# Rows of maxima issued from ScalarE's queue, first self-attention stacks loaded ahead of the last stores, dense weights loaded from unit 4 on

## The chip, the cores and the metric

The kernel runs on one core of a Trainium2 chip, as one launch. The metric is the device time of that launch in microseconds (us). The clock of TensorE is told as the granted share of full speed: 1.00 is the upper of its two levels (2.4 GHz), 0.50 the lower (1.2 GHz).

## What is computed

A transformer layer with two experts per matrix (chosen per token by a mask), followed by a memory layer; 2 batches of 512 tokens, 512 features, 16 heads:

```
x     = rms_norm(h) ; q,k,v = where(vm, x@v_qkv, x@l_qkv) ; q,k = rotary(q,k)
ctx   = softmax(causal(q k^T / sqrt(32))) v                      # self-attention, head size 32
h     = h + where(vm, ctx@v_dense, ctx@l_dense)
cq    = rms_norm(h) @ cq_w ; ck,cv = enc @ ckv_w                 # 1024 encoder rows
h     = h + softmax(cq ck^T / sqrt(16)) cv @ cdense_w            # cross-attention, head size 16
h     = h + where(vm, v_mlp, l_mlp)(rms_norm(h))                 # silu(gate) * up, down; 1376 wide
out   = memory layer: attention over W_mem-projected context, gated by W_gate, rms_norm
```

All of it is float32; a product is made of three passes over high and low parts of its operands.

## The kernel before

The five engines run instruction lists written out by hand, and semaphores order them. SyncE (SP) issues nearly all DMAs from its own queue, in program order: a wait in that list holds up every DMA behind it. ScalarE (ACT) evicts from PSUM and makes the exponentials, VectorE (DVE) makes maxima and low parts, GpSimd (POOL) splits weights into high and low parts, TensorE (PE) multiplies.

**Self-attention** is 16 units (`UNITS`) of two heads of one batch. A unit's operands are *stacks* in SBUF: `q_self`, `k_self`, `v_self`, six slots (`SLOTS`), loaded by `load_self(u)` with seven DMAs from scratch tensors in HBM (`q_scr`, `k_scr`, `v_scr`), into which the projections before were stored (`store_rotated`, four DMAs for the last k tile and the last q tile). `load_self(u)` for u of 6 and above first waits until unit u-6 has its result ("PV") in PSUM.

PE works through `self_attention_steps()`, four steps a unit. One step x holds, in this order: two score products S of unit x//4 (L693, L695; DVE takes row maxima from them, L1545), two transposed score products of the unit `lead` steps earlier (L707, L709; here called T, exponentials on ACT, L1204), the value products of the step before (L721, here V), and once a unit the transposes of the maxima (`max_rows`, L743) and of the result (`turn_back`, L733).

T needs the row maxima as two more rows of `q_self`, so that the product comes out with the maximum subtracted. These **rows of maxima** make a round trip: DVE writes `max_parts`; PE turns them (L743) into a PSUM bank; ACT copies four partitions of 512 numbers to `stage_hi` (`rows_of_maxima`, L1177), which frees the bank; SP issues two small DMAs from `stage_hi` into `q_self` (`store_rows`, L2069 for self, L2073 for cross); PE's first T of the unit waits for `rows_in`. `lead` is 9 steps, `max_rows` of unit u stands at step 4u+5, its first T at step 4u+9.

`stage_hi` is also the staging buffer of the last stores, so that ACT's first rows wait until these have landed. SP's list at the start of self-attention is: `load_self(0)` and `(1)` between the projections, then `load_self(2)`, `(3)`, the stores of the last k and q tile, a wait until they have landed, `load_self(4)`, and then for each u: one eighth of the dense weights (u below 8), `store_rows(u)`, `load_self(5)` at u = 0 and `load_self(u+5)` at u from 1 to 10. At u = 10 SP also waits until POOL has split the dense weights, and loads `cq_w` and a row of norm weights.

S products, `max_rows` and `turn_back` share four PSUM banks in turn, T has three.

**Cross-attention** has 16 units again, eight steps each, with `max_rows` four steps ahead of the unit's first T, as before and after. Here T (L783, exponentials L1226), `max_rows` and `turn_back` (L811) share three banks in turn, so that every T waits for the exponential of three places earlier. SP's list for each u: `store_rows(u)`, the loads of unit u+5, and at u = 2 the first weights of the feed-forward (`load_ff(0)`, 2.3 MB) and a row of norm weights.

Of the kernel before, what the change touches and what calls it, by code (L numbers as in the profile page):

```python
# [14 lines left out]
P = 128  # L15
# [51 lines left out]
def raw32(ap):  # L67

    return ap.bitcast(F32)


def self_attention_steps():

    rows_lag, values_lag = 2, 1
    lead = TB + 5
# [64 lines left out]
def xattn_kernel(nc, x, ctx_in, pos, tt, ln_in_w, ln_attn_w, ln_cross_w, v_qkv, l_qkv, v_dense, l_dense,  # L140
# [46 lines left out]
    with ctx:  # L187
# [89 lines left out]
        for kind in ("self", "cross"):  # L277
            q_stacks[kind] = [sb_at(f"q_{kind}{s}", [P, 2, L], F32R, area_a + 8 * s * KB) for s in range(SLOTS)]
            k_stacks[kind] = [sb_at(f"k_{kind}{s}", [P, 2, L], F32R, area_a + (8 * s + 4) * KB) for s in range(SLOTS)]
            v_stacks[kind] = [sb_at(f"v_{kind}{s}", [P, 512], F32, v_at[s]) for s in range(SLOTS)]  # L280
        probs = sb_at("probs", [P, 4, 2, L], F32, area_b)
# [772 lines left out]
        def _(act):  # L1054
# [108 lines left out]
            def rows_of_maxima(kind, u):  # L1163
                acc = wait_filled(act, (kind, "max_rows", u))
                v = u + (0 if kind == "self" else UNITS)
                if v == 0:

                    for i in range(2):
                        act.wait_ge(stage_out[i], 32 * ((stage_no[("rotT", "q", T - 1)] + 1) // 2))
# [3 lines left out]
                if v >= 2:  # L1173

                    slot, use = slot_of[("self" if v - 2 < UNITS else "cross", (v - 2) % UNITS)]
                    act.wait_ge(rows_in[slot], 32 * (use + 1))
                free(act.activation(stage_hi[0:4, v % 2, :], acc[0:4, :], ACT.Copy), (kind, "max_rows", u))  # L1177
# [753 lines left out]
        def _(sp):  # L1931
# [124 lines left out]
            for c, t in ROTATED[-2:]:  # L2056
                store_rotated(c, t)
            stored(("rotT", "q", T - 1))
            for i in range(2):
                sp.wait_ge(v_out[i], 16 * (T // 2))  # L2060

            def store_rows(kind, u):

                wait_emptied(sp, (kind, "max_rows", u))
                v = u + (0 if kind == "self" else UNITS)
                for part in range(2):
                    slot = slot_of[(kind, u)][0]
                    if kind == "self":
                        sp.dma_start(raw32(q_stacks[kind][slot][ONES + part:ONES + part + 1, :, :]),  # L2069
                                     raw32(stage_hi[2 * part:2 * part + 2, v % 2, :])).then_inc(rows_in[slot], 16)  # L2070
                    else:
                        row = GROUPS[part] + CROWS
                        sp.dma_start(raw32(q_stacks[kind][slot][row:row + 2, :, :]),  # L2073
                                     raw32(stage_hi[0:4, v % 2, :])).then_inc(rows_in[slot], 16)


            load_self(4)
            for u in range(UNITS):
                if u < 2 * KH:

# [108 lines left out]
```

## Time and profile before

| | |
|---|---|
| median of 3 runs | 1079.55 us (1073.98 to 1090.95) |
| the profiled execution's own time | 1070.36 us |
| its span, first to last instruction | 1068.5 us |
| PE busy | 951.8 us, 89% of the span |
| DVE, ACT, POOL busy | 526.3, 421.9, 176.8 us |
| mean granted TensorE clock | 0.935 |

The profile is of one execution, whose time lies below the three runs. An engine's busy time says how long it had an instruction in hand; DMA-issuing instructions aren't counted in it. In a timeline, a row is: start, duration, engine, line, operation, destination and sources, count of merged instructions, and in brackets the idle time before it and what ended that.

### The profile page before, as it was taken

The numbers are of one execution on the slowest core, as the hardware profiler recorded it, in microseconds if no ns is written. First come the engines' busy times: TensorE is split into PE (matmuls) and PEld (weight loads), VectorE is DVE, ScalarE is ACT, GpSimd is POOL, SyncE is SP. The second block draws the span as 40 slices with busy tenths as digits, with TensorE's granted clock in tenths as the row PEclk, the third lists the DMA queues.
The fourth block names the chain that finished last, engine by engine and source line by source line (L and its number), as shares of the span: only waits on it lengthen the run. The fifth ranks groups of instructions, "written<-read, shape, count | busy, mean of one in ns | idle before, by whom it ended". The sixth has DMA issues, their size and how long they took to land. (4 is left out here: it accounts for less than half of the span.)

```text
span 1068.5 us, 14286 instructions
## 1 busy us (share of the span) xinstructions
PE 951.8 (89%) x5092; PEld 678.5 (64%) x5092; DVE 526.3 (49%) x831; ACT 421.9 (39%) x836; POOL 176.8 (17%) x190
## 2 busy tenths in 40 slices
PE   6668996999999969899999979999999877889996
PEld 5547884555556733334443369999998775667775
DVE  4236555355543467678887262222233444445543
ACT  3353220444444216577777742121213232333331
POOL 2446431005122110220000022121103000000000
PEclk9879996899999967899999989999999998799998
DMA  9834378565409141533320050102022231010000
GB/s 326 286 130 139 119 217 207 130 155 142 110 2 169 40 128 42 156 75 93 78 59 3 2 178 1 52 1 90 1 89 66 76 121 43 1 40 10 20 20 30
DMA packets 90152, 97.46 MB, mean 91 GB/s; under 512 B 22920, under 2 KB 60884, under 8 KB 90068
## 3 DMA queue, kind: packets, MB, share of 16 engines
q1 hardware_dynamic: 89888, 96.23, 31.8%
q8 instruction: 52, 0.85, 0.4%
q14 instruction: 32, 0.26, 0.1%
q0 software_dynamic: 128, 0.10, 0.0%
q10 hardware_dynamic: 52, 0.01, 0.0%
HBM read 70.76 MB, written 25.17 MB: 90 GB/s over the span
## 5 line engine op out<-in xcount | busy, mean ns | idle before, releaser
L1578 DVE TENSOR_REDUCE row_max<-pair 128x1 f32<-128x1024 f32 x128 | 153.6, 1221 | 38.0 <-PE pair L773 34.9
L1226 ACT ACTIVATE cprobs<-work 128x512 f32<-128x512 f32 x174 | 97.1, 595 | 38.3 <-PE work L783 37.7
L551 PE MATMUL pair<-ff_hi,actT_hi 128*128 128x384 f32 (+1 forms) x280 | 97.4, 348 | 7.2 <-PEq L935 7.2
L552 PE MATMUL pair<-ff_lo,actT_hi 128*128 128x384 f32 (+1 forms) x280 | 97.0, 346 | 0.0
L553 PE MATMUL pair<-ff_hi,actT_lo 128*128 128x384 f32 (+1 forms) x280 | 96.9, 346 | 0.0
L1265 ACT ACTIVATE silu_g<-pair 128x384 f32<-128x384 f32 (+1 forms) x40 | 18.3, 458 | 191.3 <-PE pair L553 191.3
L1646 DVE TENSOR_TENSOR hid<-pair,silu_g 128x384 f32<-128x384 f32 (+1 forms) x40 | 20.6, 516 | 142.8 <-ACT silu_g L1265 142.8
L1204 ACT ACTIVATE probs<-pair 128x512 f32<-128x512 f32 (+3 forms) x128 | 49.8, 435 | 83.1 <-PE pair L709 82.9
L783 PE MATMUL work<-q_cross,k_cross 50*128 50x512 f32 x174 | 64.3, 441 | 10.0 <-ACT cprobs L1226 5.6
L773 PE MATMUL pair<-k_cross,q_cross 48*128 48x512 f32 x256 | 67.2, 520 | 5.3 <-DVE row_max L1578 4.2
L799 PE MATMUL acc<-cprobs,v_cross 128*32 128x512 f32 x512 | 71.5, 631 | 0.1
L773 PEld LDWEIGHTS pair<-k_cross,q_cross 48*128 48x128 f32 x256 | 26.1, 201 | 69.2 <-issue 55.2
L1821 POOL TENSOR_TENSOR ff_lo<-ff_raw,ff_hi 128x1536 fp32r<-128x1536 f32 (+3 forms) x13 | 38.5, 2958 | 146.1 <-ACT ff_hi L1088 146.1
L551 PEld LDWEIGHTS pair<-ff_hi,actT_hi 128*128 128x128 f32 x280 | 53.5, 191 | 10.1 <-issue 8.4
L1226 ACT ACTIVATE cprobs<-acc 128x512 f32<-128x512 f32 x82 | 49.1, 598 | 21.8 <-PE acc L783 21.1
L552 PEld LDWEIGHTS pair<-ff_lo,actT_hi 128*128 128x128 f32 x280 | 53.4, 191 | 1.9
L553 PEld LDWEIGHTS pair<-ff_hi,actT_lo 128*128 128x128 f32 x280 | 53.5, 191 | 0.7
L707 PE MATMUL pair<-q_self,k_self 98*128 98x256 f32 (+2 forms) x128 | 46.6, 422 | 4.9 <-DMA q_self<-stage_hi 4.9
L721 PE MATMUL acc<-probs,v_self 128*64 128x512 f32 (+3 forms) x256 | 50.5, 475 | 0.2 <-ACT xs L1183 0.2
L551 PE MATMUL acc<-ff_hi,hidT_hi 128*128 128x512 f32 x110 | 46.3, 421 | 1.9 <-DVE hidT_lo L1666 1.3
L783 PEld LDWEIGHTS work<-q_cross,k_cross 50*128 50x128 f32 x174 | 29.6, 196 | 26.3 <-ACT cprobs L1226 16.1
L1545 DVE TENSOR_REDUCE row_max<-work 128x1 f32<-128x128 f32 (+2 forms) x64 | 30.5, 491 | 31.2 <-PE work L695 29.4
(333 smaller groups left out, 2130.2 us busy)
## 6 DMA issues: line engine op xcount, KB each, us to landing
q_self<-q_scr SPq DMA_DIRECT2D x48, 128.0 KB, 3.0
k_self<-k_scr SPq DMA_DIRECT2D x48, 128.0 KB, 3.2
cv_scr<-cv_tile SPq DMA_DIRECT2D x8, 512.0 KB, 9.1
v_scr<-v_tile SPq DMA_DIRECT2D x8, 512.0 KB, 3.6
v_self<-v_scr SPq DMA_DIRECT2D x16, 256.0 KB, 3.8
k_cross<-ck_scr SPq DMA_DIRECT2D x32, 128.0 KB, 2.9
v_cross<-cv_scr SPq DMA_DIRECT2D x16, 256.0 KB, 3.8
q_cross<-cq_scr SPq DMA_DIRECT2D x32, 128.0 KB, 3.4
```

Source lines behind the costliest of these rows:

```text
L551: pe.matmul(acc, s_hi, m_hi, start=first, stop=False)
L552: pe.matmul(acc, s_hi, m_lo, start=False, stop=False)
L553: return pe.matmul(acc, s_lo, m_hi, start=False, stop=last)
L707: pe.matmul(acc[:, first:L], ks[0:ONES + 2, j, r * P:(r + 1) * P], qs[0:ONES + 2, j, first:L], start=True, stop=True)
L721: mm = pe.matmul(acc[j * 64:(j + 1) * 64, r * P:L], vs[:, (2 * r + j) * 64:(2 * r + j + 1) * 64], probs[:, n % 4, j, r * P:L], start=(r == ...
L773: mm = pe.matmul(acc[:, h, :], qs[g:g + CROWS, j, i * P:(i + 1) * P], ks[g:g + CROWS, j, :], start=True, stop=True)
L783: mm = pe.matmul(acc[:, :], ks[g:g + CROWS + 2, j, c * P:(c + 1) * P], qs[g:g + CROWS + 2, j, :], start=True, stop=True)
L799: mm = pe.matmul(acc[(2 * j + h) * 32:(2 * j + h + 1) * 32, :], vs[:, block_no * 32:(block_no + 1) * 32], cross_prob(u, 2 * r + j, h), sta ...
L1204: free(act.activation(probs[:, n % 4, j, r * P:L], acc[:, r * P:L], ACT.Exp, scale=scale), ("self", "T", u, r, j))
L1226: free(act.activation(cross_prob(u, r, h), acc[:, :], ACT.Exp, scale=scale), ("cross", "T", u, r, h))
L1578: free(dve.tensor_reduce(row_max[:, u % 2, i, j:j + 1], acc[:, :, :].rearrange("p a b -> p (a b)"), AX, ALU.max, negate=True), product)
L1821: pool.tensor_tensor(lo, raw, hi.bitcast(F32), ALU.subtract).then_inc(weights_ready[s], 1)
```

## The change

ACT, having copied a unit's rows of maxima and waited until that copy is done, issues the two small DMAs itself, for self- and cross-attention; SP's `store_rows` is gone. In self-attention the rows get a buffer of their own (`self_rows`, in the place of `mixed`, whose last readers are waited for through `rotated`), no longer `stage_hi`. The step list's `lead` is one step shorter: the first T of unit u stands at step 4u+8. SP's list becomes: `load_self(2)`, the last k store, `load_self(3)`, the last q store, `load_self(4)`, `(5)`, then for each u an eighth of the dense weights (u from 4 to 11) and `load_self(u+5)`; the wait for the last stores comes at u = 3, ahead of the first unit of batch 1; the wait for the split dense weights and the loads of `cq_w` and norm weights come at u = 15.

```diff
 def self_attention_steps():
-    lead = TB + 5
+    lead = TB + 4
...
+        self_rows = sb_at("self_rows", [P, 2, L], F32R, area_d + 32 * KB)
...
             def rows_of_maxima(kind, u):
-                acc = wait_filled(act, (kind, "max_rows", u))
+                product = (kind, "max_rows", u)
+                acc = wait_filled(act, product)
                 v = u + (0 if kind == "self" else UNITS)
                 if v == 0:
-                    for i in range(2):
-                        act.wait_ge(stage_out[i], 32 * ((stage_no[("rotT", "q", T - 1)] + 1) // 2))
+                    act.wait_ge(rotated, 2 * T)
...
                 if v >= 2:
-                    slot, use = slot_of[("self" if v - 2 < UNITS else "cross", (v - 2) % UNITS)]
-                    act.wait_ge(rows_in[slot], 32 * (use + 1))
-                free(act.activation(stage_hi[0:4, v % 2, :], acc[0:4, :], ACT.Copy), (kind, "max_rows", u))
+                    before = slot_of[("self" if v - 2 < UNITS else "cross", (v - 2) % UNITS)]
+                    act.wait_ge(rows_in[before[0]], 32 * (before[1] + 1))
+                rows = (self_rows if kind == "self" else stage_hi)[:, v % 2, :]
+                free(act.activation(rows[0:4, :], acc[0:4, :], ACT.Copy), product)
+                wait_emptied(act, product)
+                slot = slot_of[(kind, u)][0]
+                qs = q_stacks[kind][slot]
+                for part in range(2):
+                    if kind == "self":
+                        dst, src = qs[ONES + part:ONES + part + 1, :, :], rows[2 * part:2 * part + 2, :]
+                    else:
+                        dst, src = qs[GROUPS[part] + CROWS:GROUPS[part] + CROWS + 2, :, :], rows[0:4, :]
+                    act.dma_start(raw32(dst), raw32(src)).then_inc(rows_in[slot], 16)
...
             for u in range(2, TB):
                 load_self(u)
-            for c, t in ROTATED[-2:]:
-                store_rotated(c, t)
-            stored(("rotT", "q", T - 1))
-            for i in range(2):
-                sp.wait_ge(v_out[i], 16 * (T // 2))
-
-            def store_rows(kind, u):
...
-            load_self(4)
+                store_rotated(*ROTATED[u - TB])
+            load_self(TB)
+            load_self(TB + 1)
+
             for u in range(UNITS):
-                if u < 2 * KH:
-                    e, k = divmod(u, KH)
+                if TB <= u < TB + 2 * KH:
+                    e, k = divmod(u - TB, KH)
                     sp.dma_start(w_raw["dense"][:, e, k, :], dense_w[e][k * P:(k + 1) * P, :]).then_inc(raw_in[0], 16)
-                store_rows("self", u)
-                if u == 0:
-                    load_self(5)
                 if 1 <= u < UNITS - SLOTS + 1:
+                    if u + SLOTS - 1 == PAIRS:
+                        stored(("rotT", "q", T - 1))
+                        for i in range(2):
+                            sp.wait_ge(v_out[i], 16 * (T // 2))
                     load_self(u + SLOTS - 1)
-                if u == 10:
+                if u == UNITS - 1:
                     wait_weights(sp, "dense")
                     sp.dma_start(cq_raw[:, :, :], rows(cq_w)).then_inc(small_w_in, 16)
...
             for u in range(UNITS):
-                store_rows("cross", u)
                 if 1 <= u < UNITS - SLOTS + 1:
```

## Rows read from the trace of the kernel before

**Rows 1.** Busy time by stretch: start:end, length, PE, PEld, DVE, ACT, POOL, clock, DMA share, GB/s.

```profile
176.00:188.00 12.00, 5.03 (x19) 3.17 (x17) 4.48 (x11) 0.59 (x1) 0.00 (x0) 0.50 0.95 237
...
200.00:240.00 40.00, 40.00 (x260) 23.23 (x261) 19.80 (x53) 19.17 (x48) 0.00 (x0) 1.00 0.63 155
...
288.00:297.00 9.00, 7.85 (x31) 3.86 (x29) 2.33 (x7) 3.36 (x6) 5.59 (x5) 0.64 0.17 56
```

**Rows 2.** Timeline of PE, start of self-attention.

```profile
175.55 1.06 PE L743 MATMUL work<-ident,max_parts 128*4 128x128 f32 x4
...
181.32 0.79 PE L693 MATMUL work<-k_self,q_self 96*128 96x512 f32 x1 [3.35 <-ACT stage_hi L1177]
...
182.91 0.67 PE L693 MATMUL work<-k_self,q_self 96*128 96x384 f32 x1
...
188.10 0.80 PE L707 MATMUL pair<-q_self,k_self 98*128 98x512 f32 x1 [3.72 <-DMA q_self<-stage_hi]
```

**Rows 3.** Timeline of ACT, the first rows of maxima and those of unit 11.

```profile
180.68 0.59 ACT L1177 ACTIVATE stage_hi<-work 4x512 fp32r<-4x512 f32 x1 [8.16 <-DMA q_scr<-stage_lo]
...
282.22 0.57 ACT L1177 ACTIVATE stage_hi<-work 4x512 fp32r<-4x512 f32 x1
```

**Rows 4.** Timeline of SP's queue in self-attention: last store, rows of units 0 and 11.

```profile
174.87 1.90 SPq L1974 DMA_DIRECT2D q_scr<-stage_lo  x1
...
184.37 1.30 SPq L2069 DMA_DIRECT2D q_self<-stage_hi  x2
...
285.72 1.18 SPq L2069 DMA_DIRECT2D q_self<-stage_hi  x2
```

**Rows 5.** Timeline of PE, units 9 to 11 of self-attention.

```profile
276.55 0.87 PE L721 MATMUL acc<-probs,v_self 128*64 128x384 f32 x4
...
281.34 0.60 PE L743 MATMUL work<-ident,max_parts 128*4 128x128 f32 x4
...
283.93 0.44 PE L693 MATMUL work<-k_self,q_self 96*128 96x384 f32 x1
...
285.22 0.87 PE L721 MATMUL acc<-probs,v_self 128*64 128x384 f32 x4
...
290.15 0.55 PE L707 MATMUL pair<-q_self,k_self 98*128 98x512 f32 x1 [1.15 <-DMA q_self<-stage_hi]
...
298.32 0.87 PE L721 MATMUL acc<-probs,v_self 128*64 128x384 f32 x4
```

**Rows 6.** Timeline of ACT in cross-attention: rows of units 3, 4 and 5.

```profile
436.61 0.57 ACT L1177 ACTIVATE stage_hi<-acc 4x512 fp32r<-4x512 f32 x1
437.08 1.05 ACT L1226 ACTIVATE cprobs<-work 128x512 f32<-128x512 f32 x2
...
457.68 0.57 ACT L1177 ACTIVATE stage_hi<-acc 4x512 fp32r<-4x512 f32 x1
...
470.27 0.57 ACT L1177 ACTIVATE stage_hi<-acc 4x512 fp32r<-4x512 f32 x1
```

**Rows 7.** Timeline of PE in cross-attention, around unit 3's rows.

```profile
438.86 1.10 PE L811 MATMUL work<-add_halves,xs 128*128 128x64 f32 x8
...
446.43 0.79 PE L783 MATMUL work<-q_cross,k_cross 50*128 50x512 f32 x1 [4.36 <-DMA q_cross<-stage_hi]
```

**Rows 8.** Instructions of line 2073: count, duration (ns) least/median/most, first and last start.

```profile
L2073 SPq DMA_DIRECT2D q_cross<-stage_hi x32: 597/615/689, 399.4 to 599.1; - x32
```

**Rows 9.** Timeline of ACT at the start: a DMA that ACT's own queue issues.

```profile
1.57 0.28 ACTq L1095 DMA_DIRECT2D tt_next<-in_mask_BxS_ik_dram  x1
```

**Rows 10.** Timeline of SP's queue in cross-attention: norm weights, then unit 3's rows.

```profile
437.89 0.95 SPq L2136 DMA_DIRECT2D w_row<-attn_ln_post_attn_w_dram  x1
438.88 1.27 SPq L2073 DMA_DIRECT2D q_cross<-stage_hi  x2
```

**Rows 11.** Timeline of POOL and of PE: last split of the dense weights, first dense product.

```profile
265.14 1.28 POOL L1812 TENSOR_TENSOR w_lo_dense<-w_raw_dense,w_hi_dense 128x512 fp32r<-128x512 f32 x1
...
334.96 0.47 PE L551 MATMUL acc<-w_hi_dense,actT_hi 128*128 128x512 f32 x1
```

More of the change, by code:

```diff
@@ L2055, in _ @@
                 load_self(u)
-            for c, t in ROTATED[-2:]:
-                store_rotated(c, t)
-            stored(("rotT", "q", T - 1))
-            for i in range(2):
-                sp.wait_ge(v_out[i], 16 * (T // 2))
-            def store_rows(kind, u):
[L2064 to L2074, printed above, removed]
-            load_self(4)
+                store_rotated(*ROTATED[u - TB])
+            load_self(TB)
+            load_self(TB + 1)
             for u in range(UNITS):
-                if u < 2 * KH:
-                    e, k = divmod(u, KH)
+                if TB <= u < TB + 2 * KH:
+                    e, k = divmod(u - TB, KH)
                     sp.dma_start(w_raw["dense"][:, e, k, :], dense_w[e][k * P:(k + 1) * P, :]).then_inc(raw_in[0], 16)
-                store_rows("self", u)
-                if u == 0:
-                    load_self(5)
                 if 1 <= u < UNITS - SLOTS + 1:
+                    if u + SLOTS - 1 == PAIRS:
+                        stored(("rotT", "q", T - 1))
+                        for i in range(2):
+                            sp.wait_ge(v_out[i], 16 * (T // 2))
                     load_self(u + SLOTS - 1)
-                if u == 10:
+                if u == UNITS - 1:
                     wait_weights(sp, "dense")
```

## The prediction

> **What bounds the kernel now.** I read the page first (PE 89% busy, so the time goes where PE waits or runs at the lower clock), then the waits of PE, then a table of busy time by stretch, then the timelines of PE, ACT and SP at each wait. In settled self-attention PE is busy without a gap at clock 1.00, with ACT and DVE at half [rows 1]: a faster round trip of the rows of maxima is worth nothing there. It is worth something at three places, where PE stood still for rows.
>
> First, the start. PE turned unit 0's maxima by 175.55 + 1.06 = 176.61. ACT copied them only at 180.68, having waited 8.16 us for the last q store to leave `stage_hi`, PE standing 3.35 us for the bank that the copy frees; SP, with `load_self(4)` and dense weights ahead of them, issued the rows at 184.37, and the first T began at 188.10, after 3.72 us more [rows 2 to 4]. From 176 to 188 the clock was 0.50 [rows 1].
>
> Second, unit 11 of self-attention. Its rows were copied by 282.22 + 0.57 = 282.79, but issued at 285.72: ahead of them in SP's list stood `load_self(15)` and the two loads of u = 10. T waited 1.15 us, and the clock over the stretch around it is 0.64 [rows 1, 3 to 5].
>
> Third, unit 3 of cross-attention: copied by 437.18, issued at 438.88 behind the first feed-forward weights, landed at 446.43, PE idle for 4.36 us [rows 6, 7, 10].
>
> **The change, part by part.**
>
> *Start (gain 5.6 us).* `self_rows` removes the 8.16 us wait: `rotated` was complete before PE could turn those products. The copy can start when the transposes end, 176.7, and the bank is free at 177.3, so that PE doesn't stand the 3.35 us. PE then has the rest of the scores up to the first T of the shorter `lead`: from 177.97 (181.32 less 3.35) for 182.91 − 181.32 = 1.59 us, to 179.56. ACT issues at 177.3. The wait left over is set by the landing. Nearest row: SP's, issued at 184.37 and used at 188.10, 3.73 us [rows 2, 4], so 181.0 and 1.44 us of waiting: 3.35 + 3.72 − 1.44 = 5.6. Bounds: landing in time, 7.1; landing like the store issued at 174.87 whose end let ACT go at 180.68, some 5.7 us [rows 3, 4], 3.6. I take 3.73 because it is the same transfer under nearly the same queue.
>
> *Unit 11 (gain 4.4 us).* From one V of the second step to the next takes 285.22 − 276.55 = 8.67 us, and 298.32 − 285.22 = 13.10 with the stall [rows 5]: 4.43, of which only 1.15 is the wait and the rest the lower clock behind it. ACT would issue at 282.9, 2.8 us earlier than SP did; `cq_w` also moves to u = 15. Nothing else in the rows is late there. If the clock fell anyway, about 1.2.
>
> *Unit 3 of cross (gain 8.5 us).* From the copy of unit 3 to that of unit 4 are 457.68 − 436.61 = 21.07 us, to the next 470.27 − 457.68 = 12.59 [rows 6]. ACT would issue at 437.25, and T is due at 446.43 − 4.36 = 442.07 [rows 7]: 4.8 us, against 3.73 and 4.43 (285.72 to 290.15) [rows 4, 5] for rows behind a load in SP's queue. I take the whole 8.5; the other end is 0.
>
> *DMA issues on ACT (loss 9.8 us).* The trace of before has no such DMA on ACT. SP spent 615 ns on each cross one, 1.18 us on a self pair [rows 4, 8]; ACT's own small loads at the start took 0.28 [rows 9]; the longest issue in the rows is SP's 1.90, into a full queue [rows 4]. I take SP's 0.615: same transfer, same shape. Behind it in ACT's list wait the next step's two exponentials, and behind these PE, by its three banks. In cross-attention at unit 3: copy done 437.18, two issues to 438.41 and some 0.05 for ACT to see its own copy; the two exponentials that ran from 437.08 for 1.05 [rows 6], the second ending 0.45 after the first of 0.60, would end at 439.51. The `turn_back` on the second one's bank began at 438.86 [rows 7]: PE is about 0.7 us late, and has no gap to catch up in. Units 2 to 15, 14 × 0.7 = 9.8. At 0.28 each the exponentials end at 438.84, in time: loss 0. At 0.95 each, the norm weights' issue just ahead of those rows [rows 10], 1.35 × 14 = 19.
>
> In self-attention the same 1.2 us cost nothing by these rows: ACT is busy 19.17 of 40 us [rows 1], T has three banks to itself, and V uses an exponential one step (2.2 us) after it.
>
> *Shorter lead, settled self-attention (0).* After the change `max_rows` precedes what began at 283.93, and T is due at 290.15 − 1.15 = 289.00: 5.1 us, plus 0.4 for the transposes' own share [rows 5]. The copy ends 282.79 − 281.34 = 1.45 after the transposes begin [rows 3, 5], so a landing may take 4.0 us. 3.73 fits, 4.43 would cost 0.4 a unit. I take 0.
>
> *Tail (loss 2.0 us).* For unit 15 the three score steps that cover this are missing (about 0.6 each, as 283.93 to the T after it): 4.0 − 1.9 = 2.1 against 3.73, a wait of 1.6; unit 14 lacks one, 0.4. SP, no longer held by `store_rows`, loads cross keys at that time, which can lengthen the landing.
>
> *Dense weights, four units later (0).* The last piece now follows `load_self(15)`: some 35 us later than before. POOL's last split ended at 266.42, the first dense product was at 334.96 [rows 11]; the cover is 68 us, and it leaves 33. Were it gone, each us would go onto the path. `cq_w` follows; its first use is later still. The store wait at u = 3 ends 30 us before anybody comes to it. The k store between `load_self(2)` and `(3)` puts the latter back by two issues of 0.5, for a unit whose scores are four steps off.
>
> **Sum.** −5.6 − 4.4 − 8.5 + 9.8 + 2.0 = −6.7 us. Against the profiled execution's own 1070.36 that is 1063.7; that execution lies 9.2 below the median, so I set the sum against the median: 1079.55 − 6.7 = 1073.
>
> **Rivals.** *ACT's issues are cheap* (0.28, [rows 9]): −16.5, 1063. For: ACT's clockwork there was as short as SP's shortest. Against: those came from HBM, eight rows; the shape of rows 8 took SP double.
>
> *The feed-forward load delays unit 3's rows all the same*: +1.8, 1081. It decides from a landing over 4.8 us; SP's took 446.43 − 438.88 = 7.55 [rows 7, 10], in one queue with that load. The Trainium skill's page "DMA: Bandwidth & Descriptors", section "Issuing engines are not separate DMA queues", speaks for it: DMAs of all issuing engines run on the same 16 DMA engines, and another issuer only saves issue time. By that rule the rows would come at about 444.8 (437.25 + 7.55) and 2.7 us of the stall would stay. The same page's "Queues, rings and completion order" speaks against it: each DMA engine alternates between the issuers' queues, so that the rows wouldn't stand behind the whole load; no run shown yet has both at once.
>
> *The start gains nothing* (the rows sit behind 2 MB of stacks now issued earlier; the edit doesn't do what it says): −1.1, 1078.5. It decides from a landing of 8 us; against, 3.73 to 5.7.
>
> *Slower: the shorter lead makes every self unit wait.* Its place is the first T of units 1 to 13, its price (landing − 4.0) × 13. It turns the sum from 4.5 us on; at 5.1, the stall is 1.1, 14.3 in all, +7.6, 1087. A stall of 1.15 brought the lower clock once [rows 1, 5]; did it each time, 4.4 × 13 = 57 against 0, so +50, 1130. For: 4.43 was seen, and the stacks of the same unit load at this time. Against: ACT's queue holds nothing else.
>
> **Chances.** Forecast 0.48, cheap issues 0.17, unit 3 stalls all the same 0.13, start gains nothing 0.09, slower 0.13. The forecast's own range, with bounds of the start and the issue cost in part, is 1065 to 1082. For 8 in 10 I go from 1058 (cheap issues and the best start, −18) to 1087 (slower rival without the clock); the runs of before alone spread over 17 us. About 2% (21.6 us, below 1058 or above 1101) is what a measurement of this kernel can tell from no change: faster 0.10 (cheap issues and a low median), slower 0.05 (the rival with the clock), same 0.85.
>
> **What would show it.** Right: first T at about 181 and the clock back some 6 us earlier; no wait for `q_self` at unit 11; units 3 to 4 of cross 13.3 apart and the others too, against 12.6, with PE idle before `turn_back` for an exponential. Wrong: ACT-queue issues far from 0.6; a wait of PE for rows at each self unit; a stall at unit 3; dense products that wait for POOL.

## The result, and the profile after

The changed kernel is not faster: 1086.2 us in the median of 12 runs (1076.16 to 1093.9), the kernel before 1082.26 in 12 runs beside it (1068.43 to 1090.95). The ratio is 1.0064, 95% interval 1.0034 to 1.0094. The forecast was 1073; that the difference stays under 2% was expected at 0.85. Ratios compare undisturbed runs only, medians all of them, which is why the two can differ by some tenths of a per cent; what an edit does is read below from the stretches of the profiled executions.

The profiled execution of the changed kernel has a span of 1086.6 us and an own time of 1088.41, near its median. Stretches that answer to [rows 1], in the same columns:

```profile
176.00:188.00 12.00, 7.65 (x30) 4.77 (x30) 4.69 (x11) 2.27 (x5) 0.00 (x0) 0.50 1.12 245
318.00:330.00 12.00, 7.33 (x30) 3.07 (x27) 0.00 (x0) 3.58 (x8) 1.89 (x2) 0.72 0.74 124
605.00:630.00 25.00, 23.38 (x89) 8.42 (x92) 1.00 (x4) 12.33 (x24) 0.00 (x0) 0.56 0.00 1
```

The start is still at 0.50, and there are two new stretches at a low clock: the end of self-attention and the end of cross-attention. The timeline of the same kernel, lines of PE, ACT and SP (PE answers to [rows 2, 5, 7], ACT to [rows 3, 6], SP to [rows 4]):

```profile
175.99 0.66 SPq L1998 DMA_DIRECT2D q_self<-q_scr  x1
...
176.77 0.59 ACT L1177 ACTIVATE self_rows<-work 4x512 fp32r<-4x512 f32 x1 [4.12 <-PE work L744]
177.38 1.81 ACTq L1186 DMA_DIRECT2D q_self<-self_rows  x2
...
182.96 0.43 SPq L2002 DMA_DIRECT2D v_self<-v_scr  x1
...
184.01 0.80 PE L708 MATMUL pair<-q_self,k_self 98*128 98x512 f32 x1 [4.35 <-DMA q_self<-self_rows]
...
309.69 0.33 SPq L2017 DMA_DIRECT2D k_cross<-ck_scr  x1
...
315.01 0.59 ACT L1177 ACTIVATE self_rows<-work 4x512 fp32r<-4x512 f32 x1 [0.93 <-PE work L744]
315.63 1.20 ACTq L1186 DMA_DIRECT2D q_self<-self_rows  x2
...
319.27 0.42 SPq L2019 DMA_DIRECT2D v_cross<-cv_scr  x1
...
323.08 0.80 PE L708 MATMUL pair<-q_self,k_self 98*128 98x512 f32 x1 [4.67 <-DMA q_self<-self_rows]
...
438.46 1.30 ACTq L1186 DMA_DIRECT2D q_cross<-stage_hi  x2
...
444.70 0.50 PE L784 MATMUL work<-q_cross,k_cross 50*128 50x512 f32 x1 [0.44 <-DMA q_cross<-stage_hi]
...
508.61 0.57 ACT L1177 ACTIVATE stage_hi<-acc 4x512 fp32r<-4x512 f32 x1
509.20 1.27 ACTq L1186 DMA_DIRECT2D q_cross<-stage_hi  x2
510.58 1.09 ACT L1235 ACTIVATE cprobs<-work 128x512 f32<-128x512 f32 x2 [1.41 <-PE acc L800]
511.23 0.50 PE L784 MATMUL work<-q_cross,k_cross 50*128 50x512 f32 x1 [0.31 <-ACT cprobs L1235]
...
605.21 1.30 ACTq L1186 DMA_DIRECT2D q_cross<-stage_hi  x2
606.62 0.60 ACT L1235 ACTIVATE cprobs<-work 128x512 f32<-128x512 f32 x1 [1.44 <-PE acc L800]
607.27 0.49 PE L784 MATMUL work<-q_cross,k_cross 50*128 50x512 f32 x1 [0.57 <-ACT cprobs L1235]
...
632.14 1.10 PE L812 MATMUL work<-add_halves,xs 128*128 128x64 f32 x8 [0.72 <-ACT xs L1192]
```

Five things are to be seen. ACT copies unit 0's rows at 176.77 instead of 180.68, but they take 6.6 us to land (177.38 to 184.01), with SP issuing 14 loads of stacks at the same time (175.99 to 182.96). The wait at unit 11 is gone. Unit 15's rows take 7.45 us (315.63 to 323.08), between SP's 20 loads of cross keys and values, issued from 309.69 to 319.27; in the kernel before these came only after the rows (the fence below). In cross-attention ACT's pair of issues (1.27) stands between the copy and the next exponentials, for which PE then waits; the row at 510.58 puts ACT's idle 1.41 down to PE, but the issues fill 509.20 to 510.47 of it. And the last unit's issue at 605.21 is followed by a stretch at 0.56. SP's queue in the kernel before, from unit 15's rows to the first keys:

```profile
320.76 1.16 SPq L2069 DMA_DIRECT2D q_self<-stage_hi  x2
321.96 0.40 SPq L2094 DMA_DIRECT2D cd_raw<-in_L_xattn_cdense_w_dram  x1
322.52 0.35 SPq L2008 DMA_DIRECT2D k_cross<-ck_scr  x1
```

To see where the time went, both executions are cut at the same events: PE's first turning of maxima (L743, L744), ACT's copies of the rows of a unit (L1177), DVE's last reciprocal of self-attention, and the last `turn_back` of cross-attention (615.74 before, 632.14 after). Two more executions of the kernel before and one of the changed kernel, from the last group of experiments, stand beside them. The third of before, in brackets, took 1093.87 us, more than any of the 12 runs of that kernel; it is kept out of the means (two executions each), and with it the last line would be +4.3 instead of +10.0.

```
stretch (us)                        before                    after            means, after - before
first turning to copy of unit 2     25.58  25.74 ( 29.66)   23.89  24.05     -1.7
self, copy of unit 2 to unit 14    111.53 120.31 (113.04)  106.63 106.70     -9.3
copy of unit 14 to last reciprocal  19.85  19.85 ( 19.84)   26.99  28.36     +7.8
  to first copy of cross-attention  66.22  66.51 ( 66.45)   66.02  66.76      0.0
cross, copy of unit 0 to unit 3     37.88  36.80 ( 36.80)   38.66  39.31     +1.7
  unit 3 to 4                       21.07  20.94 ( 22.01)   15.68  15.82     -5.3
  unit 4 to 5                       12.59  13.15 ( 20.56)   14.62  20.07     +4.5
  unit 5 to 15                     127.63 127.71 (133.84)  136.46 137.97     +9.6
copy of unit 15 to last turn_back   17.84  21.55 ( 17.84)   27.52  18.75     +3.4
  to the end of the span           452.76 454.86 (456.75)  454.46 450.54     -1.3
span                              1068.5  1081.8 (1092.1)  1086.6 1083.6    +10.0
```

With 0.5 for the time ahead of the first stretch the differences add up to the last line (to a rounding of 0.1). The first pair of profiles alone differs by 18.1 us, because that execution of the kernel before was a short one; the ratio of the runs means 6.9 us (0.0064 of 1082; 3.7 to 10.2), and the medians of all 12 runs differ by 3.9. One thing of the cut has to be kept in mind: the shorter lead puts one product T and four V more into the first stretch (12 and 20, before 11 and 16, as counted in the traces) and as many fewer into the third (20 and 44, before 21 and 48). The change did remove time at the three places where the forecast saw PE stand, and put more back at three others.

### The profile page after: what moved, and what is told of

Read it like the earlier page. It is cut to its first block and busy times, and to the rows that moved or that the text cites. A ratio compares the mean times of both kernels' runs of the same rounds, so it can differ in the third digit from the quotient of the medians.

```text
span 1086.6 us, 14286 instructions
## 1 busy us (share of the span) xinstructions
PE 964.5 (89%) x5092; PEld 680.5 (63%) x5092; DVE 529.7 (49%) x831; ACT 425.0 (39%) x836; POOL 177.1 (16%) x190
## 5 line engine op out<-in xcount | busy, mean ns | idle before, releaser
L1655 DVE TENSOR_TENSOR hid<-pair,silu_g 128x384 f32<-128x384 f32 (+1 forms) x40 | 20.6, 516 | 145.5 <-ACT silu_g L1274 145.5
L784 PE MATMUL work<-q_cross,k_cross 50*128 50x512 f32 x174 | 69.0, 458 | 10.0 <-ACT cprobs L1235 9.5
L800 PE MATMUL acc<-cprobs,v_cross 128*32 128x512 f32 x512 | 75.4, 666 | 0.0
L1835 POOL TENSOR_SCALAR sum_sq<-sum_sq 128x1 f32<-128x1 f32 x24 | 6.3, 262 | 239.8 <-ACT square_out L1079 239.5
```

Source lines behind the costliest of these rows:

```text
L784: mm = pe.matmul(acc[:, :], ks[g:g + CROWS + 2, j, c * P:(c + 1) * P], qs[g:g + CROWS + 2, j, :], start=True, stop=True)
L800: mm = pe.matmul(acc[(2 * j + h) * 32:(2 * j + h + 1) * 32, :], vs[:, block_no * 32:(block_no + 1) * 32], cross_prob(u, 2 * r + j, h), sta ...
```

## Experiments

**Four that undo one thing each.** The theory after the first pair of profiles (account A): the gains are real, and are given back by the flood of cross keys at the end of self-attention (SP's 20 loads in a row), by ACT's issues in each cross unit, and by loads that delay unit 0's rows.

*Cross rows back on SP* (`e1_cross_rows_sp`):

```diff
 def rows_of_maxima(kind, u):
...
+    if kind == "cross":
+        return
     wait_emptied(act, product)
...
 for u in range(UNITS):
+    store_rows(u)
     if 1 <= u < UNITS - SLOTS + 1:
```

> The changed kernel, with the rows of cross-attention issued by SP again, between the same loads as in the kernel before; self-attention as changed. Account A (ACT's two issues per cross unit hold its next exponentials): the settled cross unit goes from 13.47 us back to 12.57, 12 units, so -10 to -11; the stall at unit 3 comes back, +5; in all -5 to -6 against the changed kernel, and the exponentials' idle time for PE is small again. Rival B (the units are longer for a reason other than the issues, the place of the copy or the lower clock of that execution): the unit stays near 13.4 and the time is +5 for the stall.

Measured: 1077.65 us, ratio to before 1.0038 (0.9992 to 1.0084). The settled unit is 12.59 us (502.45 to 515.04), and the exponentials follow the copy at once:

```profile
515.04 0.57 ACT L1177 ACTIVATE stage_hi<-acc 4x512 fp32r<-4x512 f32 x1
515.52 1.04 ACT L1234 ACTIVATE cprobs<-work 128x512 f32<-128x512 f32 x2
```

Here they start 0.48 us after the copy, in the changed kernel 1.97 (510.58 less 508.61). The stall at unit 3 is back (22.45), and unit 4 to 5 takes 20.55, at clock 0.50 from 456 to 476. Account A holds for the unit, where the issues cost 0.9 us; by the ratios the time is only some 3 us below the changed kernel's, not 5 to 6, as these two units cost more than the 5 us allowed for them.

*SP's cross keys held* (`e3_hold_cross_keys`):

```diff
+last, use = slot_of[("self", UNITS - 1)]
+sp.wait_ge(rows_in[last], 32 * (use + 1))
 for u in range(SLOTS):
     load_cross_keys(u)
```

> The changed kernel, with SP waiting for the landed rows of self unit 15 ahead of its first load of cross keys. Account A (the 20 loads of cross keys and values that SP now issues at 310 to 320 delay the rows on their way): ACT's issue of unit 15 to PE's first T goes from 7.45 us to 4 or less, PE's wait of 4.67 to 1.6 or less, the clock there stays at 1.00, and the dense layer starts some 5.5 us earlier; time -5 to -6 against the changed kernel. Rival B (rows from ACT's queue land late there whatever SP does): the wait stays at 4 to 5 and the time the same. Rival C (the keys are then late for cross-attention): a wait of PE for stacks near 385, time above the changed kernel.

Measured: 1076.83 us, ratio 1.0021 (0.9986 to 1.0055). Timeline of ACT and SP:

```profile
315.45 1.19 ACTq L1186 DMA_DIRECT2D q_self<-self_rows  x2
...
317.85 0.33 SPq L2017 DMA_DIRECT2D k_cross<-ck_scr  x1
```

SP goes on when the rows have landed: 2.40 us after the issue, where the flood made it 7.45. No wait for unit 15's rows is left; the clock from 318 to 330 is 1.00, as the busy table of this kernel shows:

```profile
318.00:330.00 12.00, 10.31 (x69) 6.60 (x67) 2.96 (x7) 6.12 (x14) 3.78 (x4) 1.00 0.97 185
```

From unit 14's copy to the last reciprocal are 20.35 us, and the first copy of cross-attention comes at 392.19 instead of 399.20. Account A, and the keys are not late. In all profiles the two sets lie apart: with the shorter lead and the keys not held this stretch takes 25.6 to 28.4 us (seven executions), with the keys held 20.0 to 20.6 (five).

*Stacks of units 4 and 5 held* (`e4_hold_self_4_5`):

```diff
+first, use = slot_of[("self", 0)]
+sp.wait_ge(rows_in[first], 32 * (use + 1))
 load_self(TB)
 load_self(TB + 1)
```

> The changed kernel, with SP waiting for the landed rows of self unit 0 ahead of load_self of units 4 and 5. Account A (those 14 loads delay unit 0's rows): landing 3.7 us in place of 6.6, first T at about 181.2 in place of 184.0, time -2.5 to -3 against the changed kernel, more if the clock is back earlier. Rival B (the loads of units 2 and 3 and the last stores, which stand ahead of them, are what delays the rows): first T stays at 183.5 to 184, time the same. Rival C: units 4 and 5 then wait for their stacks (due some 30 us later), time above.

Measured: 1082.8 us, ratio 1.0051 (0.9994 to 1.0109); over all runs too little to tell from the changed kernel, but the stretch is clear. Timeline of ACT, SP and PE:

```profile
176.80 1.81 ACTq L1186 DMA_DIRECT2D q_self<-self_rows  x2
...
181.09 0.32 SPq L1998 DMA_DIRECT2D q_self<-q_scr  x1
...
181.12 0.79 PE L708 MATMUL pair<-q_self,k_self 98*128 98x512 f32 x1 [2.04 <-DMA q_self<-self_rows]
```

The landing takes 4.3 us, and the first stretch 21.45 in place of 23.89. Unit 1 then waits 0.42 us for its rows. Account A. Over all profiles with the shorter lead the stretch takes 23.3 to 24.1 us without the hold (seven executions) and 20.4 to 21.6 with it (five).

*Four issues on ACT* (`e8_four_issues`; the waits for `rows_in` count the added DMAs):

```diff
-dst, src = qs[GROUPS[part] + CROWS:GROUPS[part] + CROWS + 2, :, :], rows[0:4, :]
-act.dma_start(raw32(dst), raw32(src)).then_inc(rows_in[slot], 16)
+for i in range(2):
+    row = GROUPS[part] + CROWS + i
+    dst, src = qs[row:row + 1, :, :], rows[2 * i:2 * i + 2, :]
+    act.dma_start(raw32(dst), raw32(src)).then_inc(rows_in[slot], 16)
```

> The changed kernel, with each cross rows DMA split in two (one row each, same bytes), so that ACT issues four per cross unit. Account A (each issue of about 0.6 us on ACT is late for the next exponentials, and PE has no slack): two more cost 1.2 to 1.3 us a unit, the settled unit is 14.7 us, time +15 to +18 against the changed kernel. Rival B (what costs is ACT's wait for its own copy or the landing, not the number of issues): the unit stays at 13.5, time within 2 us of the changed kernel.

Measured: 1132.49 us, ratio 1.0564 (1.0495 to 1.0634), by the ratios 5% above the changed kernel. Timeline of ACT and PE:

```profile
489.52 2.36 ACTq L1192 DMA_DIRECT2D q_cross<-stage_hi  x4
491.98 1.08 ACT L1241 ACTIVATE cprobs<-work 128x512 f32<-128x512 f32 x2 [2.49 <-issue]
...
492.63 0.79 PE L787 MATMUL work<-q_cross,k_cross 50*128 50x512 f32 x1 [1.39 <-ACT cprobs L1241]
```

Two more issues take 1.09 us more (2.36 less 1.27), and the shortest units, which pass at clock 1.00 (4 to 5: 14.57), are 1.1 longer than the changed kernel's 13.47: account A. But units 5 to 15 take 161.93 us, 16.2 each and 2.5 more than in the changed kernel: the clock is 0.92 from 460 to 593, where the changed kernel has 1.00, and PE's gaps are longer. That part of the size was missed.

**Mending, the lead, and one line of the kernel before.**

*Four things mended* (`e5_all_mended`): the holds of the two runs above, cross rows on SP, and the feed-forward weights at `u == 3`.

> The changed kernel with four things mended at once: cross rows issued by SP again; the first feed-forward weights one unit later, behind unit 3's rows; SP's first cross keys held for the landed rows of self unit 15; the stacks of self units 4 and 5 held for those of unit 0. Account A (the gains at units 11 and at the start are real, and are given back at the places that the first four runs showed): against the changed kernel -2.5 at the start, -7 at the end of self-attention, -0.9 a unit for 12 units of cross-attention (-10), -9 at its end (copy of unit 15's rows to the turn_back that follows the last values: 27.5 us down to 17.9), unit 3 to 4 12.6 us where the changed kernel has 15.7 (-3): -25 to -31 in the profile, some 1060 in the median. Rival B (the feed-forward load one unit later delays unit 4's rows as it did unit 3's: the stall moves on): +8 on that, 1068. Rival C (the spread between executions hides it): above 1073.

Measured: 1060.99 us, ratio 0.9814 (0.9754 to 0.9874). The size is account A's, but rival B's stall is there: it moved to unit 4 (22.17 us, and 17.12 for unit 5). Timeline of SP and PE:

```profile
438.76 0.39 SPq L2111 DMA_DIRECT2D ff_raw<-in_L_xattn_l_gate_dram  x1
...
441.12 1.28 SPq L2126 DMA_DIRECT2D q_cross<-stage_hi  x2
...
449.05 0.79 PE L784 MATMUL work<-q_cross,k_cross 50*128 50x512 f32 x1 [4.55 <-DMA q_cross<-stage_hi]
```

In SP's list the weights stand behind the loads of a unit's keys, which wait for values; so they are always issued just ahead of the next unit's rows, whichever unit it is.

*Unit 3's rows alone on ACT* (`e9_unit3_on_act`): the same with the weights left at `u == 2`, `if kind == "cross" and u != 3: return` on ACT and `if u != 3: store_rows(u)` on SP.

> As the kernel with four things mended, but with the feed-forward weights left where they are and, of the cross rows, those of unit 3 alone issued by ACT. Account A (an issue on ACT costs 0.9 us where it happens and is worth it only where SP is busy): 0.9 us a unit saved for all cross units but one, unit 3 to 4 15.7 us as in the changed kernel; 3 us above the kernel with the weights moved, some 1063. Rival B (in the cross phase the one issue on ACT is enough to bring the lower clock behind it): unit 3 to 4 over 18 us, 1066 or more.

Measured: 1057.69 us, ratio 0.978 (0.9712 to 0.9849). Unit 3 to 4 takes 14.26 us, each later unit 12.6 (14.5 at the boundary of the batches), and the end 17.83. The three stretches of self-attention are 20.45, 106.56 and 20.04. Account A's mechanism; its time, 3 us above the kernel with four things mended, was missed: it came 3.3 below, since that kernel kept a stall.

*The lead put back* (`e6_lead_back`): `lead = TB + 5` in the changed kernel.

> The changed kernel with the lead of the self-attention steps at TB + 5 again. Account A (the shorter lead does nothing in the settled part and costs only at the two ends): settled unit 8.66 us as before, PE's waits for rows of unit 0 (4.35) and of unit 15 (4.67) each shorter by one step of 0.6 to 2 us; time -1 to -4 against the changed kernel. Rival B (the shorter lead saves a step): the time is +1 to +2. Rival C (the gain at unit 11 came from the lead, not from ACT's issue): a wait at unit 11 comes back, +4.

Measured: 1084.89 us, ratio 0.999 (0.9934 to 1.0046); its runs spread from 1071.99 to 1102.64, and over all runs it can't be told from the changed kernel. But none of the accounts had the place: a wait is there at the boundary of the two batches. Timeline of ACT and PE:

```profile
271.35 0.57 ACT L1177 ACTIVATE self_rows<-pair 4x512 fp32r<-4x512 f32 x1
271.95 1.17 ACTq L1186 DMA_DIRECT2D q_self<-self_rows  x2
273.16 1.08 ACT L1060 ACTIVATE actT_hi<-work 128x512 fp32r<-128x512 f32 x2 [1.24 <-issue]
...
274.54 0.39 PE L694 MATMUL work<-k_self,q_self 96*128 96x256 f32 x1 [1.73 <-DVE actT_lo L1406]
```

With the longer lead, unit 10's rows fall into the step in which ACT copies the finished context; the issue holds that copy up, DVE's lower part comes later, PE waits 1.73 us, and from unit 10's copy to unit 11's are 15.84 us. With the shorter lead the boundary falls between units 9 and 10, which are 11.24 apart. Units 2 to 14 take 113.51 us instead of 106.63: 4.6 of the difference stand at this boundary, the other 2.3 in unit 2 to 3 (10.99), where the clock was still at 0.50 until 204. At the end of self-attention the longer lead has no wait for unit 15 (20.93), though SP's loads come there too: they begin at 318.90, 2.4 us ahead of ACT's issue at 321.30, in the changed kernel 5.9 us ahead (309.69 and 315.63).

*Late `cq_w` in the kernel before* (`e7_late_cq`): `if u == 10:` becomes `if u == UNITS - 1:`.

> The kernel before, with one line changed: cq_w and the norm weights loaded at u = 15 in place of u = 10 of self-attention. Account A (unit 11's rows were late by all that stood ahead of them in SP's list; without these two loads SP issues them about 1.5 us earlier, load_self of unit 15 still ahead): the wait of 1.15 us of PE goes, and with it the lower clock, -4.4 in the profile against the kernel before. Rival B (load_self of unit 15 alone is enough): a wait of 0.5 or more stays at unit 11, with the lower clock, time as before. Rival C (the two loads now stand ahead of unit 15's successor work, the cross keys): a stall at the end of self-attention, time above before.

Measured: 1081.38 us, ratio 1.0037 (0.9993 to 1.0081), no difference over all runs. In the profile the wait at unit 11 is gone, and units 2 to 14 take 107.32 us instead of 111.53 in the first profile of before: -4.2, account A. In that profile this one line gives the gain at unit 11 without ACT.

**What costs on ACT.**

*Unit 15's cross rows on SP* (`e10_last_unit_sp`): the changed kernel with `if kind == "cross" and u == UNITS - 1: return` on ACT and `store_rows(u)` on SP for that unit.

> The changed kernel with one exception: the cross rows of the last unit, 15, are issued by SP. Account A (ACT's issue at the last unit makes PE miss an exponential there, and the lower clock that follows lasts to the end of the phase): from the copy of unit 15's rows to the turn_back behind the last values 17.9 us in place of 27.5, granted clock 1.00 there; time -9 to -10 against the changed kernel. Rival B (the lower clock at the end comes from the gaps of the units before): 25 us or more, time the same.

Measured: 1076.67 us, ratio 0.9982 (0.9942 to 1.0021). The end takes 17.83 us, at clock 1.00:

```profile
603.00:621.00 18.00, 15.88 (x95) 5.97 (x94) 1.00 (x4) 13.37 (x27) 0.00 (x0) 1.00 0.01 2
```

Account A, with one reservation: the second profile of the changed kernel has 18.75 there. Of six executions with ACT's issues (in one case four) directly behind unit 15's copy five have 26.3 to 28.8 us, one 18.75; of ten without it nine have 17.8 to 17.9, and one (the kernel before) 21.55. So with the issue the lower clock was likely there, not certain: the execution with 18.75 has the same gap of PE behind the issue (0.57 us, at 616.96).

*Issues put off* (`e12_issues_put_off`): `rows_of_maxima` only notes a cross unit's two DMAs in `put_off`, and ACT's step loop issues them.

```diff
 for step_no, todo in enumerate(cross_steps):
+    if put_off and step_no > rows_at + (2 if len(put_off) == 1 else 1):
+        wait_emptied(act, ("cross", "max_rows", rows_u))
+        dst, src, slot = put_off.pop(0)
+        act.dma_start(raw32(dst), raw32(src)).then_inc(rows_in[slot], 16)
```

> The changed kernel with ACT's two cross issues put off: the first behind the exponentials of the next step, the second behind those of the step after. Account A (it is the two issues back to back, ahead of exponentials that PE needs, that cost 0.9 us; ACT has some 0.6 to 0.9 us of idle time in a step): the settled unit 12.6 to 12.9 us, the end of the phase 18 to 20 us, time -14 to -20 against the changed kernel. Rival B (the rows come one to two steps later than PE needs them): a wait for rows in each unit, 14 us or more. Rival C (each issue costs its 0.6 wherever it is put): 13.3 to 13.8.

Measured: 1072.84 us, ratio 0.9926 (0.9884 to 0.9967). The settled unit is 12.57 to 12.60 us, as if ACT issued nothing:

```profile
507.48 0.57 ACT L1179 ACTIVATE stage_hi<-acc 4x512 fp32r<-4x512 f32 x1
507.95 0.57 ACT L1246 ACTIVATE cprobs<-work 128x512 f32<-128x512 f32 x1
508.18 0.62 ACTq L1233 DMA_DIRECT2D q_cross<-stage_hi  x1
508.43 0.57 ACT L1246 ACTIVATE cprobs<-work 128x512 f32<-128x512 f32 x1
```

The issue runs beside the second exponential, and the 0.6 us pass while ACT would wait for PE. Account A, for the units and the time; rival B appears at unit 3 alone, whose late rows cost a wait of 2.29 us (18.44 to unit 4). The end takes 22.85 us and not the 18 to 20 expected. The edit also takes ACT's wait for its own copy out of its place; the run with four issues shows that the issues themselves cost.

*Weights ahead of the keys* (`e11_weights_ahead_of_keys`): all cross rows on SP, the holds as above, and `load_ff(0)`, with the norm weights behind it, moved ahead of unit 2's loads of keys, behind a wait for unit 2's landed rows.

> As the kernel with four things mended, but the feed-forward weights are issued one unit earlier, ahead of SP's loads of cross keys and behind the landed rows of unit 2, so that all cross rows stay with SP. Account A (the keys' loads wait for the values of the unit before, and what follows them in SP's list always falls just ahead of the next rows; ahead of the keys there are some 8 us of room): no wait for rows at units 3 or 4, all units 12.6 us; some 1.7 us below the kernel that gave unit 3's rows to ACT, 1055 to 1058. Rival B (the 2.3 MB are still landing when unit 3's rows are issued, or the keys come late behind them): a wait of 3 to 4.5 us at unit 3 and the lower clock, +8.

Measured: 1056.99 us, ratio 0.9814 (0.9761 to 0.9868), level with unit 3 on ACT. Timeline of SP and PE:

```profile
417.32 0.40 SPq L2111 DMA_DIRECT2D ff_raw<-in_L_xattn_l_gate_dram  x1
...
427.31 1.27 SPq L2126 DMA_DIRECT2D q_cross<-stage_hi  x2
...
433.68 0.60 PE L784 MATMUL work<-q_cross,k_cross 50*128 50x512 f32 x1 [1.49 <-DMA q_cross<-stage_hi]
```

Account A's time, but between the accounts at unit 3: issued 10 us behind the weights and directly behind a unit's keys, the rows still took 6.4 us; the stall is 1.49 us, and unit 3 to 4 17.73.

*Unit 3 on ACT, lead put back* (`e14_unit3_on_act_lead_back`):

> As the kernel with unit 3's cross rows on ACT, the fastest so far, with the lead of self-attention back at TB + 5. Account A (with the longer lead ACT issues unit 9's rows just when the context of the first batch is to be copied; DVE and PE wait for that copy and the clock falls): from the copy of unit 9's rows to that of unit 10 15.8 us in place of 11.2, time +4.6 less 1 to 2 for shorter waits at the two ends, some +3. Rival B (the 15.8 us of the run with the lead put back were of that one execution): 11.2 to 11.4 us, time within 2 us or faster.

Measured: 1061.44 us, ratio 0.9822 (0.9752 to 0.9892). Its profiled execution lies far above that median (span 1086.4), so only one wait is read from it: the 1.73 us behind DVE's lower part are there again, with 14.31 us from unit 10's copy to unit 11's (the expectation counted the unit one too low). Account A for the place; 3.75 us above the kernel with the shorter lead in the medians, with overlapping intervals.

**The two kernels again, and all rows on ACT.** Which terms of the first pair of profiles are fixed, and which come and go? `f1_before_again` and `f2_before_a_third_time` are the kernel before, `f3_after_again` the changed kernel.

> The kernel before, profiled a second time. If the 18.1 us between the first two profiles are the edit's, unit 2 to 14 of self-attention is 111.5 us again, unit 3 to 4 of cross-attention 21.1, units 4 to 15 140.2 and its end 17.8, and the span 1068. If the first profile was a lucky execution, one or more of these is 3 to 10 us longer, most likely behind the stall at unit 3 (22 and 20 us instead of 21 and 12.6), with a lower granted clock, and the span 1075 to 1085.

Measured: span 1081.8. Cross-attention is nearly as in the first profile, but units 2 to 14 of self-attention take 120.31. PE waited 1.04 us at 288.68, where [rows 5] has 1.15; the clock then stayed low for longer:

```profile
288.00:318.00 30.00, 29.32 (x111) 15.64 (x111) 8.65 (x23) 9.23 (x20) 7.35 (x7) 0.54 0.00 1
```

> The kernel before, profiled a third time. As for the second: either the same stretches as in the first profile, or one of them longer by 3 to 10 us with a lower granted clock.

Measured: span 1092.1. The first stretch is 29.66 and unit 4 to 5 20.56, both at a low clock behind the stalls at the start and at unit 3:

```profile
188.00:200.00 12.00, 12.00 (x44) 6.35 (x43) 2.93 (x8) 4.09 (x9) 0.00 (x0) 0.50 0.40 86
450.00:480.00 30.00, 25.24 (x102) 10.13 (x106) 18.02 (x17) 14.20 (x27) 14.61 (x6) 0.62 0.22 57
```

> The changed kernel, profiled a second time. If its terms are fixed: end of self-attention some 27 us from unit 14's copy to the last reciprocal, settled cross unit 13.47 us, end of cross-attention 27.5 us, span 1080 to 1087. If one of them comes and goes, most likely the end of cross-attention (17.9 with the clock at 1.00), the span is 1075 to 1078.

Measured: span 1083.6. End of self-attention 28.36 and unit 5 to 15 137.97, as fixed terms; the end 18.75, so that one comes and goes; unit 4 to 5 20.07, which the first profile had at 14.62.

*All rows on ACT* (`e15_rows_on_act_put_off`): the changed kernel with both holds of SP and with all cross rows but unit 3's put off.

> All rows stay with ACT: unit 3's cross rows issued at once, those of the other cross units put off by one and two steps, and the loads of self units 4 and 5 and of the first cross keys held as in the kernel with four things mended. Account A (only the place in ACT's list costs): settled cross unit 12.58 us, unit 3 to 4 14 to 16 us, 1056 to 1060, as the versions that gave the cross rows back to SP. Rival B (ACT as issuer costs something besides): above 1063.

Measured: 1062.37 us, ratio 0.9873 (0.9814 to 0.9932). The settled unit is 12.58, unit 3 to 4 14.30; the end takes 23.00, at 0.61 from 590 to 606. The time lies between the two accounts. ACT as the issuer costs nothing in the settled units, but 5 us remain at the end, as with the issues put off above (22.85); the clock fell there with waits of PE (0.51, 0.54, 0.32) no longer than in the kernel with unit 3 alone on ACT (0.51, 0.54, 0.52). What makes it fall is not settled; the kernel before had it once too (21.55), so ACT need not be the cause.

## Why the prediction was wrong

The sum of the forecast was -6.7; the runs give +6.9, the first pair of profiles +18.1. The step that failed stands behind two of its terms: the rows were to land 3.73 us after ACT's issue, whatever SP does at the time. They took 6.6 us at the start and 7.45 at the tail, both times with SP's loads beside them that the change itself had set free, and these two terms are off by 3.9 and 5.1 us. The largest single difference of the first pair, 9.7 us at the end of cross-attention, comes from a term that the sum lacked. That the median came out near the 1087 of the slower rival is chance: its mechanism, a wait at every self unit, did not occur. By the forecast's own steps, in the first pair:

*Tail: the failed step at its dearest.* "Loss 2.0 us" is +7.1 (19.85 to 26.99). The mechanism stands in the forecast's own sentence, SP loads the cross keys at that time, but it was given no price: the sum took a landing of 3.73, and 20 loads beside the rows made it 7.45. Holding the keys took back 6.6 of the 7.1 (unit 14's wait of 0.92 us stayed, at 1.01; unit 15's of 4.67 went). With the longer lead and the keys not held the stretch took 20.93, in one execution: the loss needed both, the freed SP and the shorter lead. The Trainium skill, page "DMA: Bandwidth & Descriptors", section "Issuing engines are not separate DMA queues", says that DMAs of all issuers interleave on the same 16 DMA engines and a second issuer saves only issue time. This case agrees at the end of self-attention: 7.45 us beside SP's flood, 2.40 without, both from ACT's queue.

*Start: mis-sized, with the same cause.* -5.6 was forecast, bounds 3.6 to 7.1; -1.7 came, outside the bounds. ACT copied at 176.77 and issued at 177.38, as worked out (176.7 and 177.3). The landing took 6.6 us, longer than either row it was bounded by, because the change itself put 14 loads beside it. PE's wait is 4.35 where 1.44 was forecast, which is 2.9 of the 3.9 missed; the products that the shorter lead adds to this stretch stand in the rest. With two stacks held the stretch is 21.45, -4.1, and 20.45 with unit 3 alone on ACT.

*Unit 11: right.* -4.4 forecast, -4.9 over units 2 to 14. In the second profile of before that stall cost more (120.31), while the changed kernel stands at 106.6 and 106.7.

*Unit 3 of cross-attention: too large.* -8.5 forecast, -5.4 measured. The stall went, to 0.44 us, but the rows took 6.24 us from ACT's queue (438.46 to 444.70), between the 3.73 of the sum and SP's own 7.55 there, and not under 4.8: of the rival that the weights delay them anyway, this half was true. It cost only the 0.44; of the 3.1 us missed, ACT's issue is 0.9 (counted here for this unit), and 1.91 a wait of PE for DVE's `max_parts` (below). Four runs that leave cross unit 3 as changed and don't have that wait take 13.9 to 14.1 for it.

*Issues on ACT: the right mechanism and nearly the right size.* 0.615 us each was forecast, 1.27 a pair came; 0.7 us a unit was worked out, 0.9 measured (13.47 against 12.58). Over all cross units the term was +9.8; units 0 to 3 and 4 to 15 show +0.8 and +10.9. The latter holds 1.2 at unit 4 to 5 (14.62 against 13.47) that come and go. The rivals with cheap issues and with waits at every self unit both fell: in self-attention PE waited for rows only at units 0, 14 and 15.

*End of cross-attention: a term that was missing.* The 14 issues were counted as equal. The last one falls where no scores are left between the probabilities, and PE's gap of 0.57 us there (607.27) stood ahead of 25 us at 0.56: +9.7 in the first pair, +3.4 in the means. The second execution of the changed kernel has the gap and not the loss.

*Shorter lead: 0 was right for the settled units, not for the pair of edits.* It takes unit 10's issue out of the step with the context copy; with ACT as issuer and the longer lead that boundary takes 4.6 us more (15.84 against 11.24).

*Dense weights: right.* No product waits for POOL.

The differences from the forecast in the first pair are +5.1 (tail), +3.9 (start), -0.5 (unit 11), +3.1 (unit 3), +1.9 (issues), +9.7 (end) and some +1.6 in stretches that the change doesn't touch: 24.8 in all, from -6.7 to 18.1. The runs give some 11 us less than that pair: the profile of before on which the sum was made lay 9 us below the median, and the second one has 13.3 us more, 12.5 of them in two stretches, units 2 to 14 and the end of cross-attention.

Unit 4 to 5 takes 13 us in one execution and 20 in another. A wait of PE for DVE's `max_parts` stands ahead of unit 4's copy: 1.91 and 1.80 us in the two profiles of the changed kernel, none, 1.36 and 2.50 in the three of the kernel before. The record shows where it comes from. These are DVE and POOL in the changed kernel:

```profile
449.38 3.44 POOL L1821 TENSOR_TENSOR ff_lo<-ff_raw,ff_hi 128x1536 fp32r<-128x1536 f32 x1
449.43 3.42 DVE L1539 TENSOR_TENSOR max_parts<-row_max,max_parts 128x8 fp32r<-128x8 f32 x1
```

DVE's instruction, 0.17 us in the median, lasts as long as POOL's split of the first feed-forward weights beside it. Over all 18 profiles, in each of the 34 cases in which it took more than 0.5 us, an instruction with which POOL splits weights was running when it began and ended some 0.02 to 0.03 us ahead of it; without POOL beside it, it never took more than 0.18 (525 cases). With the weights one unit later (`e5_all_mended`) the wait came one unit later too (1.19 us, at 460.13); no run takes POOL's work away. Behind that wait the clock was at 0.50 for most of the unit in the long case (20.07 us; 0.55 from 456 to 476) and for little of it in the short one (14.62; 0.88 from 454 to 468); why is open.

## What to carry to other kernels

When an instruction that held a queue back is taken away, price what the queue does next as part of the edit: here the loads behind it started at once and landed beside the very transfer that was to be made faster. A DMA issue on a computing engine was free here behind work that others wait for, and cost most of its length ahead of it: the same two issues (1.27 us) were worth 0.9 us a unit right behind the copy, and nothing one and two steps later. A profile of one execution prices a stall by the clock that this execution happened to get, so a second profile of the kernel before is worth more than a finer sum.

## What was unexpected of the hardware

- An ACT DMA issue put behind an exponential ran while the next one was executing (508.18 for 0.62 us, exponential at 508.43), without delay to either.
- DVE's small instruction on `max_parts` took 3.42 us instead of 0.17 beside POOL's split of a weight, and ended with it.
- Fourteen to twenty loads issued by SP beside them made rows from an otherwise empty ACT queue land after 6.6 to 7.5 us, in place of 2.4 to 4.3.
- One wait of PE of about 1.1 us at the same place was followed by 4.4 us of loss in one execution and by 30 us at clock 0.54 in another; two issues more per unit cost 1.09 us of ACT, and 1.1 us of time where the clock stayed at 1.00, but 2.5 on average.
